# Router scores spread to all partitions through DRAM in a two-layer transformer kernel

### Which function is being tuned?

```python
scores = jnp.einsum('bsd,d->bs', hidden_states, router_weight) + router_bias[0]
top_scores, indices = jax.lax.top_k(scores, K)          # K = 512 of 1024
weights = jax.nn.sigmoid(top_scores)
selected = jnp.take_along_axis(hidden_states, indices[:, :, None], axis=1)
h = jax.nn.gelu(jnp.einsum('bkd,df->bkf', selected, w1) + b1)
processed = jnp.einsum('bkf,fd->bkd', h, w2) + b2
weighted = processed * weights[:, :, None]
out = flat.at[flat_idx].add(weighted.reshape(b * K, d))
```

### Which lines change?

The scores of a batch are stored as single words to a row in DRAM and loaded back from there to all partitions; the diagonals, the products with ones, the copies and TensorE's waits for them are gone. SyncE issues both, among the weight loads and row stores. The order of VectorE's weight halves around the second ranking shifts by one.

```diff
+            def store_scores(b):
+                sp.wait_ge(s_sc, 2 * b + 2)
+                sp.dma_start(score_rows[b].rearrange("t p -> p t"), routed[:, NT8 * b:NT8 * (b + 1)],
+                             allow_slow_non_contiguous=True).then_inc(s_scd[b], 16)
+
+            def spread_scores(b):
+                sp.wait_ge(s_scd[b], 16)
+                if b:
+                    sp.wait_ge(s_r, TB * NBLK)
+                sp.dma_start(scores[b][:, :], score_rows[b].rearrange("t p -> (t p)").unsqueeze(0).to_broadcast([P, T])).then_inc(s_sb[b], 16)
+
             store(0)
             store(1)
-            for n in range(3):
-                chunk(n)
+            store_scores(0)
+            chunk(0)
+            spread_scores(0)
+            chunk(1)
+            chunk(2)
...
+            store_scores(1)
             store(LAST)
+            spread_scores(1)
             for n in range(7, NCH):
                 chunk(n)
...
-            def take_scores(b, bank):
-                act.wait_ge(s_bc, b + 1)
-                act.activation(scores[b][:, :].rearrange("p (a n) -> p a n", a=2), ps[:, bank:bank + 2, :], ACT.Copy).then_inc(s_sb, 1)
...
-            def diagonals(b):
...
-                dve.tensor_tensor(diag[b][:, :, :], const.ident[:, :].unsqueeze(1).to_broadcast([P, NT8, P]),
-                                  routed[:, tiles].unsqueeze(2).to_broadcast([P, NT8, P]), ALU.mult).then_inc(s_diag, 1)
...
-                    dve.wait_ge(s_sb, b + 1)
+                    dve.wait_ge(s_sb[b], 16)
...
-            diagonals(1)
-            for n in range(4, 6):
+            for n in range(4, 7):
                 lower_half(n)
             for t in range(NT8):
                 rank(1, t)
-                lower_half(6 + t)
-            for n in range(6 + NT8, NCH):
+                if 7 + t < 13:
+                    lower_half(7 + t)
+            for n in range(13, NCH):
                 lower_half(n)
...
-                if n == LAST:
-                    pe.wait_ge(s_sb, 1)
...
-            def broadcast_scores(b, bank):
...
-                for a in range(2):
-                    ins = pe.matmul(ps[:, bank + a, :], const.ones[:, :], diag[b][:, 4 * a:4 * a + 4, :].rearrange("p a n -> p (a n)"),
-                                    start=True, stop=True)
```

More of the change, by code:

```diff
@@ L1020, in feed_forward_to_end @@
 def feed_forward_to_end(nc, carried, dn_packed, dn_parts, wqkT, wogT, wigT, woT, norm_w, router_w, router_b, x3, score,
-                        w1, b1, w2, b2, pairs, out, const, earlier_sems):
+                        w1, b1, w2, b2, pairs, score_rows, out, const, earlier_sems):
     ctx, sems = ExitStack(), []
@@ L1123, in feed_forward_to_end @@
         junk = put("junk", [P, T], 156)
-        diag = [put(f"diag{b}", [P, NT8, P], 16 * b) for b in range(NB)]
         xsel = [put(f"xsel{b}", [P, TB, C], 16 * b) for b in range(NB)]
@@ L1150, in feed_forward_to_end @@
         ps = carried.ps
-        TOK, Y, F, AS, BC, UP = 3, 4, 5, 6, 6, 7
+        TOK, Y, F, AS, UP = 3, 4, 5, 6, 7
         SQ_COL = 256
@@ L1248, in feed_forward_to_end @@
         s_sig = sem("weight_ready")
-        s_diag = sem("score_diagonals_ready")
-        s_bc = sem("scores_broadcast")
-        s_sb = sem("scores_taken")
+        s_scd = [sem(f"scores_of_batch_{b}_stored") for b in range(NB)]
+        s_sb = [sem(f"scores_of_batch_{b}_spread") for b in range(NB)]
         s_cnt = sem("counted")
@@ L1671, in _ @@
                 silu(n, 2)
-                if n == 2:
-                    take_scores(0, BC)
                 p_high(n, 2)
@@ L1702, in _ @@
                         pair_weights(1)
-                        take_scores(1, MY + 2)
                     for n in late[0:1]:
@@ L2129, in _ @@
                     router(1)
-                    diagonals(0)
                 gated(n, 0)
@@ L2525, in scores @@
                     pe.wait_ge(s_sg, KC)
-                elif n == LAST and t == 0:
-                    pe.wait_ge(s_sb, 1)
                 if i < 2:
@@ L2658, in down @@
                 if b == 0 and j == 0:
-                    pe.wait_ge(s_sb, NB)
                     pe.wait_ge(s_r, TB * NBLK)
@@ L2681, in last_downs @@
                     ins.then_inc(m_yt, 1)
-            def broadcast_scores(b, bank):
[L2684 to L2689, removed]
-                for a in range(2):
-                    ins = pe.matmul(ps[:, bank + a, :], const.ones[:, :], diag[b][:, 4 * a:4 * a + 4, :].rearrange("p a n -> p (a n)"),
-                                    start=True, stop=True)
-                ins.then_inc(s_bc, 1)
             for b in range(NBLK):
@@ L2774, in _ @@
                 gate_o(n, 2)
-                if n == 2:
-                    broadcast_scores(0, BC)
                 if n:
@@ L2787, in _ @@
             project_out(LAST, 3)
-            for j in range(5):
+            for j in range(6):
                 up(0, j)
-            broadcast_scores(1, MY + 2)
-            up(0, 5)
             for j in range(4):
@@ L2823, in transformer_two_layers @@
     pairs = [nc.dram_tensor(f"routed_pairs{b}", [T, 2], F32).ap() for b in range(NB)]
+    score_rows = [nc.dram_tensor(f"score_rows{b}", [NT8, P], F32).ap() for b in range(NB)]
     with ExitStack() as ctx:
@@ L2831, in transformer_two_layers @@
                             contracted(wqkT), contracted(wogT), contracted(wigT), contracted(wo1T), norm_w, router_w, router_b, x3, score,
-                            contracted(w1), b1, contracted(w2), b2, pairs, tiles(out), const, earlier_sems)
+                            contracted(w1), b1, contracted(w2), b2, pairs, score_rows, tiles(out), const, earlier_sems)
 def kernel(**inputs):
```

### Where does the old version spend its time?

The page is one execution under the profiler, slowest core; times in us unless marked ns, Lnnn a source line. Parts: engine busy times, 40 slices in busy tenths (PEclk is TensorE's granted clock), DMA queues, the critical chain, the costliest instruction groups (busy, mean ns, idle before and its releaser), DMA issues.

```text
span 900.6 us, 13691 instructions
## 1 busy us (share of the span) xinstructions
PE 883.0 (98%) x4940; PEld 715.0 (79%) x4940; DVE 621.5 (69%) x1172; ACT 402.4 (45%) x662; POOL 347.4 (39%) x334
## 2 busy tenths in 40 slices
PE   9999999999999999999999999999999999999996
PEld 7777877776888888888777888888887878888885
DVE  5945854487987798798679847765688886644333
ACT  5644343544443734644474556253532364322223
POOL 0400400004877434344333463725348232734342
PEclk9999999999999999999999999999999999999998
DMA  8532021203110000000010110010200544141321
GB/s 288 182 119 94 9 75 59 83 13 103 39 36 1 0 1 1 1 1 0 1 48 1 62 45 1 1 48 2 94 25 1 171 168 118 52 137 47 140 94 47
DMA packets 42965, 54.20 MB, mean 60 GB/s; under 512 B 6129, under 2 KB 24338, under 8 KB 42898
## 3 DMA queue, kind: packets, MB, share of 16 engines
q1 hardware_dynamic: 41074, 49.11, 16.9%
q0 software_dynamic: 1824, 4.22, 1.4%
HBM read 42.78 MB, written 10.52 MB: 59 GB/s over the span
## 4 chain that ended last, share of the span: by engine, by line
PE 68%; DVE 4%; issue 2%; ACT 2%; POOL 0%; DVEq 0%; ACTq 0%
PE ps L41 15%; PE ps L43 15%; PE ps L42 15%; PE ps L2407 8%; PE ps L2408 8%; DVE acc L1771 2%; PE ps L2548 2%; PE ps L2453 1%; PE ps L2555 1%; PE ps L2530 1%; PE ps L2691 0%; PE ps L2636 0%; PE ps L2515 0%; PE ps L2486 0%; DVE junk L1961 0%
## 5 line engine op out<-in xcount | busy, mean ns | idle before, releaser
L1771 DVE SCALAR_TENSOR_TENSOR acc<-ps,gu_scale,acc 128x512 f32<-128x512 f32 x264 | 197.4, 748 | 48.5 <-ACT acc L1466 28.5
L2407 PE MATMUL ps<-xt_hi,gu_val 128*128 128x512 f32 x352 | 140.6, 399 | 2.2 <-PEq L169 0.4
L2408 PE MATMUL ps<-xt_lo,gu_val 128*128 128x512 f32 x352 | 137.3, 390 | 0.0
L2307 POOL TENSOR_TENSOR fsg<-fsg,acc 128x512 f32<-128x512 f32 x44 | 59.1, 1342 | 107.8 <-DVE acc L1771 103.8
L1466 ACT ACTIVATE acc<-ps,gu_scale 128x512 f32<-128x512 f32 x88 | 60.7, 690 | 89.0 <-PE ps L2408 88.9
L2407 PEld LDWEIGHTS ps<-xt_hi,gu_val 128*128 128x128 f32 x352 | 66.0, 188 | 27.2 <-DVE acc L1771 11.2
L2408 PEld LDWEIGHTS ps<-xt_lo,gu_val 128*128 128x128 f32 x352 | 66.1, 188 | 12.2
L2312 POOL TENSOR_TENSOR fh_lo<-fsg,fh_hi 128x512 fp32r<-128x512 f32 x44 | 59.0, 1341 | 42.7 <-ACT fh_hi L1478 42.7
L2373 POOL TENSOR_TENSOR mh_lo<-mh,mh_hi 128x512 fp32r<-128x512 f32 x31 | 40.7, 1314 | 71.5 <-ACT mh_hi L1700 71.3
L41 PE MATMUL ps<-dn_hi,fh_hi 128*128 128x512 f32 x172 | 67.6, 393 | 0.0
L42 PE MATMUL ps<-dn_hi,fh_lo 128*128 128x512 f32 x172 | 67.1, 390 | 0.0
(11 more groups left out here) (327 smaller groups left out, 2182.9 us busy)
## 6 DMA issues: line engine op xcount, KB each, us to landing
mw_raw<-in_w SPq DMA_DIRECT2D x16, 512.0 KB, 3.6
a_nib<-in_gate_up_packed SPq DMA_DIRECT2D x88, 64.0 KB, 2.4
x<-x SPq DMA_DIRECT2D x16, 256.0 KB, 3.4
mw_raw<-x SPq DMA_DIRECT2D x8, 512.0 KB, 4.2
out<-mw_raw SPq DMA_DIRECT2D x8, 512.0 KB, 3.0
xt_raw<-in_xT SPq DMA_DIRECT2D x3, 1024.0 KB, 4.8
x<-in_x SPq DMA_DIRECT2D x3, 1024.0 KB, 5.4
a_nib<-in_down_packed SPq DMA_DIRECT2D x8, 256.0 KB, 3.5
```

Source lines behind the costliest of these rows:

```text
L1771: dve.scalar_tensor_tensor(out=a[:, :], in0=ps[:, FG + c, :], scalar=gu_scale[:, part * IT + j, c:c + 1], in1=a[:, :], op0=ALU.mult, op1=A ...
L2307: pool.tensor_tensor(f_sg[k % 2][:, :], f_sg[k % 2][:, :], acc[1][k % 2][:, :], ALU.mult).then_inc(s_h, 1)
L2407: pe.matmul(ps[:, FG + c, :], gu_val[:, o, c, :], xt_hi[b % 2][:, c, :], start=True, stop=False)
L2408: pe.matmul(ps[:, FG + c, :], gu_val[:, o, c, :], xt_lo[b % 2][:, c, :], start=False, stop=True).then_inc(s_gu, 1)
```

### How fast was the old version?

| | |
|---|---|
| time, median of 3 | 902.18 us (902.15 to 903.76) |
| span of the profiled execution | 900.6 us |
| TensorE busy | 883.0 us (98%) |
| VectorE, ScalarE, GpSimd busy | 621.5, 402.4, 347.4 us |
| scores of batch 0 complete | 641.12 us |
| scores of batch 1 complete | 727.24 us |
| diagonals, two | 1.23 us each |
| copies out of PSUM, two | 1.03 us each |

### What happened to the run time?

Slower: a run takes 1.2% more time than it did.

The changed kernel takes 913.42 us (median of 4 runs, 912.19 to 914.01) against 902.53 us before: a ratio of 1.0123, 95% interval 1.0111 to 1.0135. It is 11 us slower.

The account below looks back on a forecast made before the run. TensorE, busy 98% of the span, was taken to bound the kernel: 3.5 us of removed products less 1.2 us gives 2.3 us saved, so 899.9 us, range 898.2 to 903.0.

Parts of the forecast that it names:

- 4.5 us for the store: Each batch's store of 1024 single words to DRAM: estimated at 4.5 us, and 9 us with the broadcast load and issues.
- The first scores: Batch 0's scores, ready at 641.1, reach all partitions near 650.5 us, before ranking at 651.96: hidden, barely.
- the queue that carries weights: Per batch, the store and 512 KB broadcast load go one behind the other on a queue also carrying weights.
- The strongest way to a slower kernel: A single-word store takes 10 us or more; TensorE waits some 6 us at two places; about 905 us; slower 0.17.
- The four matrix products: Two pairs of TensorE products with ones removed: 1.74 us a pair, 3.5 us together, the most to be gained.
- VectorE's diagonals: VectorE loses two diagonals, for which TensorE was said not to wait by themselves.
- some 1 us late for the ninth `down` product: GpSimd delivers the hidden tile's low part some 1 us late for TensorE, which had about 1.4 us of slack.
- the forecast sum: Whole kernel: 3.5 us of removed products less 1.2 us gives 2.3 us saved; faster by over 0.2% at 0.58.

### Why was the prediction wrong?

The forecast was 2.3 us saved (899.9 us, 898.2 to 903.0); the kernel became 11 us slower, 913.42 us.

**The main cause is the store of single words.** The change writes a batch's 1024 scores to DRAM as 1024 words of 4 bytes, and this store lands 11.1 to 11.8 us after its issue. Stored as 128 rows of 32 bytes instead, it lands after 1.4 us, and with the ranking's reads kept contiguous (equal scores no longer told apart) the kernel takes 899.81 us against 902.12 before. The loss of 11 us goes with the words alone: the wait for the store, the 512 KB loads and SyncE's order are still there. With strided reads in that layout, which stretch a comparison of 1024 words from 1.28 to 2.2 us, it takes 906.6 us.

**The step that failed is the term "4.5 us for the store".** The forecast let each store of scores land after 4.5 us; it measured 11.1 and 11.8 us. The 4.5 us were an estimate from two transfers of another kind: a scatter of 128 pairs (2.3 us) and a 512 KB load (3.6 us). The trace of the kernel before holds no store of single words, so nothing in it priced this term; the diff's flag for a slow non-contiguous transfer was the warning. The Trainium skill ("DMA: Bandwidth & Descriptors", section "Rules for kernel authors") says that a non-contiguous last dimension becomes one descriptor per element, and to rearrange it; the trace agrees, with 1040 packets under 512 bytes in the time of one store.

**The first scores were not hidden.** The forecast had batch 0's scores reach all partitions near 650.5 us, just before VectorE begins to rank at 651.96. They arrive at 656.96. VectorE stands 7.0 us before the ranking, the multiplication by the gate behind it is late, and TensorE, which needs its result, waits 4.8 us. With batch 0 alone sent through DRAM the kernel takes 906.97 us against 901.95: 5.0 us are lost there.

**A wait was missed in batch 1.** The forecast named the queue that carries weights and did not follow it. SyncE waits for the store before it issues the broadcast load, and the next weight load stands behind that: issued at 742.56 us, where the kernel before issues it at 729.66:

```profile
729.66 32.11 SPq L1402 DMA_DIRECT2D mw_raw<-in_w  x9
```

ScalarE then waits 11.5 us for the weights, the gelu behind them in its order is late, and TensorE, which multiplies its result by `w2` (the `down` product), stands 5.1 us. This wait is a second face of the late store. With the next two weight loads issued ahead of it the time is 913.55 us, as TensorE then waits 1.8 us there and 3.9 us later for the late ranking; with rows of 32 bytes, and SyncE's order kept, this stall is gone.

**The price of a stall was too low.** The strongest way to a slower kernel was named, a store of 10 us or more, and priced at about 905 us with 6 us of waiting. TensorE waits 10.8 us, and behind each of the two long stalls the granted clock is 0.50 for 5 to 6 us of busy time, which loses 2.5 and 2.9 us more.

**What held.** The four matrix products that had spread the scores were priced at 3.5 us (1.74 us a pair; the second pair cost 1.95 us by the same spacing, with a wait of 0.4 us for VectorE's diagonals, which the forecast put at nothing), and GpSimd was expected to be some 1 us late for the ninth `down` product once they are gone. With 32-byte rows and contiguous reads TensorE waits 0.9 us there, and the gain is 2.3 us, as large as the forecast sum. That the two agree so closely is in part chance: the sum had the store land after 4.5 us, and here it lands after 1.4. The forecast sum belongs to a store that lands early, and the change has another.

**What stays open** is why 1024 words take 11 us: their number, their size, or that they fall into the same 4 KB; the runs compared two layouts and did not part these.

### What carries over to other kernels?

Before a small result is sent through DRAM, look at the store's innermost run: keep each partition's words together, and leave the reordering to the reader only after pricing its strided reads (2.2 us in place of 1.28 here). Here a store's landing could not be priced from its bytes or from a transfer with other packets: the same 4 KB landed after 1.4 us or after 11. Where one engine issues transfers in order, a wait for one transfer delays every load behind it, so list those loads and their readers before calling a latency hidden.

### What did the runs show of the hardware?

Not expected: a 4 KB store of single words landed in 11.0 to 12.1 us over all runs that have one, with the queue to itself too, though the DMA engines were busy with it for only about 1 us (share 0.43 in the first microsecond, 0.02 in the seven from 643 us on). And what is queued behind it goes slowly as well. DMA issues of the changed kernel, 641 to 652.4 us, with the first store in flight, and of the kernel before in the same stretch:

```profile
mw_raw<-in_w SPq DMA_DIRECT2D x1, 512.0 KB, 12.5
```

```profile
mw_raw<-in_w SPq DMA_DIRECT2D x2, 512.0 KB, 3.9
```

Issues of the changed kernel, 731 to 742.2 us, with the second store in flight, and of the kernel before, 630 to 780 us:

```profile
x<-x SPq DMA_DIRECT2D x4, 256.0 KB, 12.0
```

```profile
x<-x SPq DMA_DIRECT2D x12, 256.0 KB, 3.7
```

The weight load took 12.5 us in place of 3.9, and the row stores 12.0 us in place of 3.7. TensorE's clock fell to 0.50 during idle stretches of 4.8 and 5.1 us, and stayed at 1.00 through one of 0.86 us. After one of 3.11 us (rows of 32 bytes, strided reads) it was still 1.00, and fell only when TensorE had worked for 1.4 us again. Each of the two long stalls of the changed kernel cost its length and about half as much again.
